# Selective-scan recurrence of a decoder block: two pairs of states added by GpSimd, and the two output steps of a unit placed behind different scans

## The chip, the cores and the metric

The kernel runs on one core of a Trainium2 chip, as one launch, with float32 inputs and outputs. The metric is the device time of that launch in microseconds. PE is TensorE (matrix multiply), PEld its weight load, DVE is VectorE, ACT is ScalarE, POOL is GpSimd, SP is SyncE, which only issues DMAs here.

## The reference

The layer is a state-space layer (selective scan), then cross attention, then a mixture of four experts. Only the first part is touched. With B = 8 sequences, L = 224 steps, 1024 inner channels and 16 states:

```python
dt = jax.nn.softplus(dt_low @ W_dt + b_dt)
A = -jnp.exp(A_log)
def step(h, inp):
    dt_t, B_t, C_t, x_t = inp
    dA = jnp.exp(A * dt_t[..., None])
    h = h * dA + (x_t * dt_t)[..., None] * B_t[:, None, :]
    y = jnp.einsum('bdn,bn->bd', h, C_t)
    return (h, y)
_, ys = jax.lax.scan(step, h0, xs)
y = ys.swapaxes(0, 1) + xb * D
out = y * silu(z)
```

So for every channel, 16 states run over time; each step's output is the sum over the states of h times C, plus D times the input xb, all times the gate silu(z).

## The kernel before

The kernel has four stages, one after the other: input products and step sizes (`mamba_in`), the recurrence (`state_space`), attention, experts. `state_space` is the function that is changed. In the profiled execution its scans start between 321.9 and 979.9 us.

It works in 64 units u. A unit is one sequence (b = u // 8) and one block of 128 channels (u % 8), the channels on the partitions. The 224 steps are cut into 4 segments of 56, k = 0 to 3. One scan instruction of VectorE runs over the 16 states of one segment, each state's 56 steps with two steps ahead of them that carry the state over (16 x 58 = 928 elements).

What each engine does for a unit, in the order of its queue:

- ScalarE: 16 decays exp(A dt) (line 901), one unit ahead of the scans, then pieces of the diagonals of the next batch (line 912); also the key and value rows of the context for the attention stage (`keys_values`, lines 873 and 880).
- TensorE: `fill` writes the scan's inputs u B of one segment to PSUM (`ub`, line 1011), two segments ahead, and waits until the scan that used this buffer is done. `sums` adds up h times C over the states, as one product with the identity per state, which accumulates in the PSUM tile `yps` (line 1022; each float32 product shows as two MATMUL rows of the trace). The sums of unit u are spread: states 0 to 3, 4 to 7 and 8 to 11 at segments 1, 2 and 3 of unit u + 1, states 12 to 15 at segment 0 of unit u + 2. Between them stand key products (line 1052) in even units and value products (line 1062) in odd ones. An odd unit has one or two value tiles (`V_TILES`): two in the first half of a batch, one in the second.
- VectorE: for each segment the scan (line 982), and ahead of each scan but the first of a unit a copy of the last states (line 980), which needs the scan before it. Behind scan k = 0 of odd units: the rest of the keys that rounding left, `low_keys` (line 957), which needs ScalarE's key rows. Behind scan k = 2: `outputs(u - 2)`, D times the input added to the sums (line 964), then, once that is done, the product with the gate (line 969).
- GpSimd: for each segment `hc` = h times C (line 846), 896 elements a partition, after its scan. `hc` has two buffers, `h` one of four segments: scan k of a unit waits for product k of the unit before, and the first `sums` of a unit wait for all its four products. At the start of each batch of eight units, ahead of segment 0, it computes the rounding rest of the next context, `low_context` (line 832).
- SyncE issues the loads and stores; the store of a unit's output and the loads of later inputs wait for line 969.

There is no scheduler: the order on each engine is the order written here, and semaphores connect the engines. A wait stops all that is queued behind it on its engine.

Of the kernel before, what the change touches and what calls it, by code (L numbers as in the profile page):

```python
# [9 lines left out]
ALU = mybir.AluOpType  # L10
# [7 lines left out]
B, L, DM = 8, 224, 512  # L18
# [16 lines left out]
NSEG = 4  # L35
# [573 lines left out]
def state_space(nc, A_log, D, ident_in, ident, even, carry, x, W_out, Wq, xb_d, z_d, dt_d, ut_d, bt_d, cs_d, y_d, ctxT_in, Wk, bk, Wv, kh_d, kl_d, v_d, xs_d):  # L609
# [11 lines left out]
    with ctx:  # L621
# [48 lines left out]
            sem(n) for n in ("k_mm", "v_mm", "k_done", "k_split", "v_done", "kh_stored", "kl_stored"))  # L670
        zero_set, zero_stored, carry_loaded = sem("zero_set"), sem("zero_stored"), sem("carry_loaded")
        V_TILES = [(0, 1), (2, 3), (4,), (5,)]
        ZEROS = XS // (2 * P)
        block = ctx.enter_context(nc.Block())

# [139 lines left out]
        @block.gpsimd  # L815
        def _(pool):
            nc.gpsimd.memset(decay[:].rearrange("p a s n t -> p (a s n) t")[:, :, 0:2], 0.0).then_inc(edge_zeroed, 1)
            nc.gpsimd.memset(zero[:], 0.0).then_inc(zero_set, 1)
            nc.gpsimd.memset(diag[1].bitcast(F32), 0.0).then_inc(diag_zeroed[1], 1)
            pool.wait_ge(diag_zeroed[0], 1)  # L820
            pool.wait_ge(mask_loaded, 48)
            pool.wait_ge(bt_loaded[0], 96)
            for s in range(1, FA, 4):
                at = diagonal(s)
                ins = nc.gpsimd.tensor_scalar(diag[0][:, at, :, s], bt[0][:, at].bitcast(F32), mask[:, s:s + 1], None, ALU.mult)
            ins.then_inc(first_diag, 1)

            def low_context(b):
                pool.wait_ge(ctx_high, b + 1)
                if b >= 1:  # L830
                    pool.wait_ge(v_mm, NC * b)
                nc.gpsimd.tensor_tensor(cxl[:, :, 0:CTX], cxT, cxh[:, :, 0:CTX].bitcast(F32), ALU.subtract).then_inc(ctx_split, 1)

            for u in range(UNITS):
                b = u // CC
                if u % CC == 0 and b >= 1:
                    low_context(b)
                if u % CC == 0:
                    pool.wait_ge(c_loaded[b % 2], 16 * (b // 2 + 1))
                if u == 1:  # L840
                    pool.wait_ge(w_split, 2)
                if u >= 2:
                    pool.wait_ge(sum_done, u - 1)
                for k in range(NSEG):
                    pool.wait_ge(scan_done, NSEG * u + k + 1)
                    nc.gpsimd.tensor_tensor(hc[:, u % 2, k], h[:, k, :, 2:SLOT], Cc[b % 2][:, k], ALU.mult).then_inc(hc_done, 1)  # L846
                    if u == 0 and k == 0:
                        low_context(0)

        @block.scalar  # L850
        def _(act):
# [81 lines left out]
        def _(dve):  # L933
# [18 lines left out]
            def low_keys(u):  # L952
                b, q = u // CC, u % CC // 2
                dve.wait_ge(k_done, KC * b + q + 1)
                if KC * b + q >= 1:
                    dve.wait_ge(kl_stored, 16 * (KC * b + q))
                nc.vector.scalar_tensor_tensor(out=kl[:], in0=kvps[:, :, 0:EVEN], scalar=bkc[:, q:q + 1], in1=kh[:].bitcast(F32),
                                               op0=ALU.add, op1=ALU.subtract).then_inc(k_split, 1)

            def outputs(u):  # L960
                dve.wait_ge(late_loaded[u % 2], 32 * (u // 2 + 1))
                dve.wait_ge(sum_done, u + 1)
                acc = yps[:, u % 2, 0:L]
                nc.vector.scalar_tensor_tensor(out=acc, in0=late[:, u % 2, 0], scalar=Dv[:, u % CC:u % CC + 1],
                                               in1=acc, op0=ALU.mult, op1=ALU.add).then_inc(y1_done, 1)
                if u >= 2:
                    dve.wait_ge(y_stored[u % 2], 16 * (u // 2))
                dve.wait_ge(y1_done, u + 1)
                nc.vector.tensor_tensor(y[:, u % 2], acc, late[:, u % 2, 1], ALU.mult).then_inc(y_done, 1)

            for u in range(UNITS):
                dve.wait_ge(decay_done, u + 1)
                for k in range(NSEG):
                    s = NSEG * u + k
                    dve.wait_ge(fill_done, s + 1)
                    if u >= 1:
                        dve.wait_ge(hc_done, s - NSEG + 1)
                    if k >= 1:
                        dve.wait_ge(scan_done, s)
                        nc.vector.tensor_copy(slots(s)[:, :, 1], h[:, k - 1, :, SLOT - 1]).then_inc(carry_done, 1)  # L980
                        dve.wait_ge(carry_done, (NSEG - 1) * u + k)
                    nc.vector.tensor_tensor_scan(h[:, k].rearrange("p n t -> p (n t)"),  # L982
                                                 decay[:, u % 2, k].rearrange("p n t -> p (n t)"),
                                                 ub[:, s % 2, AT:AT + NS * SLOT], 0.0, ALU.mult, ALU.add).then_inc(scan_done, 1)
                    if u == 0 and k < 2:
                        low_weights(k)
                    if k == 0 and u % 2 == 1:
                        low_keys(u - 1)
                    if k == 2 and u >= 2:
                        outputs(u - 2)  # L990
            for u in (UNITS - 2, UNITS - 1):
                outputs(u)

        @block.tensor
        def _(pe):
# [17 lines left out]
                                           diag[b % 2][:, 2 * k + half, first:end, 0:width], start=True, stop=True)  # L1013
                ins.then_inc(fill_done, 1)

            def sums(u, states):
                if states[0] == 0:
                    pe.wait_ge(hc_done, NSEG * (u + 1))
                    if u >= 2:
                        pe.wait_ge(y_done, u - 1)  # L1020
                for n in states:
                    ins = nc.tensor.matmul(yps[:, u % 2, 0:L], ident[:], hc[:, u % 2, :, n], start=(n == 0), stop=(n == NS - 1))  # L1022
                if states[-1] == NS - 1:
                    ins.then_inc(sum_done, 1)

            def last_sums(u):
# [43 lines left out]
            for u in range(UNITS):  # L1070
                for k in range(NSEG):
                    if u == 0 and k in (1, 2):
                        idle_products(nc, kvps[:, 0], ident, 1)
                    if k == 0 and u >= 2:
                        sums(u - 2, range(12, NS))
                    if k >= 1 and u >= 1:
                        sums(u - 1, range(4 * k - 4, 4 * k))
                    if k >= 1 and u >= 1:
                        keys_values(u, k - 1)
                    if k == 3 and u == 0:  # L1080
                        for third in range(3):
                            keys_values(u, third)
                    if NSEG * u + k + 2 < NSEG * UNITS:
                        fill(NSEG * u + k + 2)
            sums(UNITS - 2, range(12, NS))
            last_sums(UNITS - 1)
    return sems

# [1419 lines left out]
```

## Time and profile before

| | us |
|---|---|
| median of three runs | 2545.77 |
| lowest, highest | 2536.87, 2549.82 |
| profiled execution, first to last instruction | 2540.2 |
| scans in it, first to last start | 321.9 to 979.9 |

The page lists the busy time of each engine over the span, which is a mean over four very different stages. For a change in one stage the busy time by stretch, the waits and the order of time in a few units say more. In these views a row's first number is the start in us, the second its length, then engine, line, operation, the tile written and the tiles read, and how many equal instructions the row merges; a note in brackets tells how long the engine was idle before and whom it waited for. Rows of the time order that merge several instructions give the time from the first start to the last end. The end of a matmul is modelled, so the distance from one group's start to the next one's is the better measure of TensorE's time.

### The profile page before, as it was taken

To read this page: it belongs to the slowest core of one execution; us is meant where nothing else is said; L and a number is where in the kernel's file an instruction comes from. 1 tells how busy PE (TensorE), PEld (TensorE's weight loads), DVE (VectorE), ACT (ScalarE), POOL (GpSimd) and SP (SyncE) were. 2 spreads that over 40 slices of the span, in tenths; PEclk is the share of its full clock that TensorE was granted. 3 is DMA by queue.
4 is the path that set the end of the run, shared out by engine and by line. 5 is a ranking of instruction groups with operands and counts; after the bars stand their busy time and mean duration, and the time that the engine had idled before them with its cause. 6 is when DMAs were issued, how large, how long until landed. Compare 5 with 4: busy or idle time off the path is not lost. (4 is left out here: it accounts for less than half of the span.)

```text
span 2540.2 us, 39842 instructions
## 1 busy us (share of the span) xinstructions
PE 2405.3 (95%) x14548; PEld 2011.0 (79%) x14548; DVE 1474.3 (58%) x2060; ACT 1231.9 (48%) x2663; POOL 1345.6 (53%) x960
## 2 busy tenths in 40 slices
PE   6999899999999999978999999898999999999997
PEld 5867589999999996546667766765889998999996
DVE  7804599999999995446666766663532232212312
ACT  4335387778777763324544454432532332323332
POOL 2413378878887784255566566652180070007586
PEclk9999999999999999989999999989999999999999
DMA  4326776667765665365465545631540040002323
GB/s 114 121 82 208 242 224 205 182 184 215 207 191 176 207 201 144 115 154 133 103 143 135 136 120 126 141 109 38 197 144 35 33 158 21 33 17 99 105 75 111
DMA packets 233850, 341.96 MB, mean 135 GB/s; under 512 B 35199, under 2 KB 161799, under 8 KB 232661
## 3 DMA queue, kind: packets, MB, share of 16 engines
q1 hardware_dynamic: 214981, 286.22, 39.8%
q0 software_dynamic: 14624, 50.40, 6.3%
q10 hardware_dynamic: 4080, 3.18, 0.5%
q8 instruction: 98, 1.61, 0.3%
q14 instruction: 67, 0.55, 0.1%
HBM read 212.08 MB, written 127.65 MB: 134 GB/s over the span
## 5 line engine op out<-in xcount | busy, mean ns | idle before, releaser
L982 DVE TENSOR_TENSOR_SCAN s_h<-s_decay,s_ub 128x928 f32<-128x928 f32 x256 | 527.3, 2080 | 7.7 <-PE s_ub L1011 1.1
L1022 PE MATMUL s_yps<-s_hc,identity 128*128 128x224 f32 x2016 | 424.2, 353 | 1.4 <-POOL s_hc L846 1.0
L2251 DVE TENSOR_TENSOR e_hl<-e_ps,e_hh 128x256 fp32r<-128x256 f32 x256 | 108.0, 424 | 485.6 <-ACT e_ps L2328 485.6
L901 ACT ACTIVATE s_decay<-s_dt,s_A 128x224 f32<-128x224 f32 x1024 | 388.0, 472 | 0.0
L1368 DVE TENSOR_REDUCE t_nmax<-t_ps 112x1 fp32r<-112x752 f32 x256 | 240.3, 939 | 233.6 <-PE t_ps L1694 233.2
L1022 PEld LDWEIGHTS s_yps<-s_hc,identity 128*128 128x128 f32 x2016 | 362.5, 190 | 3.4 <-POOL s_hc L846 3.0
L2327 ACT ACTIVATE e_hh<-e_ps,e_b 128x256 fp32r<-128x256 f32 x256 | 121.9, 476 | 483.4 <-PE e_ps L2364 483.0
L1325 POOL TENSOR_TENSOR t_part<-t_pT 125x672 f32<-125x672 f32 x128 | 206.9, 1617 | 263.1 <-ACT t_pT L1599 260.8
L1599 ACT ACTIVATE t_pT<-t_ps 125x448 f32<-125x448 f32 x384 | 180.9, 545 | 254.3 <-PE t_ps L1720 254.1
L846 POOL TENSOR_TENSOR s_hc<-s_h,carry 128x896 f32<-128x896 f32 x128 | 248.2, 1950 | 72.9 <-DVE s_h L982 48.4
L846 POOL TENSOR_TENSOR s_hc<-s_h,s_Cc 128x896 f32<-128x896 f32 x128 | 248.1, 1948 | 68.4 <-DVE s_h L982 49.8
L2104 POOL TENSOR_TENSOR e_w1h<-carry,e_one 128x2048 fp32r<-128x2048 f32 x12 | 43.3, 3610 | 351.8 <-PE e_ps L2364 351.7
L1694 PE MATMUL t_ps<-t_k,t_q 96*112 96x376 f32 x512 | 187.3, 448 | 33.3 <-DVE t_nmax L1368 23.6
L2364 PE MATMUL e_ps<-e_xTh,e_w1l 128*128 128x256 f32 x768 | 215.3, 280 | 0.0
L2363 PE MATMUL e_ps<-e_xTl,e_w1h 128*128 128x256 f32 x768 | 215.2, 280 | 0.0
L2362 PE MATMUL e_ps<-e_xTh,e_w1h 128*128 128x256 f32 x768 | 214.9, 280 | 0.0
L2362 PE MATMUL e_ps<-e_w2h,e_hh 128*128 128x512 f32 x512 | 205.5, 401 | 0.0
L2364 PE MATMUL e_ps<-e_w2h,e_hl 128*128 128x512 f32 x512 | 201.8, 394 | 0.0
L2363 PE MATMUL e_ps<-e_w2l,e_hh 128*128 128x512 f32 x512 | 201.6, 394 | 0.0
L1694 PEld LDWEIGHTS t_ps<-t_k,t_q 96*112 96x112 f32 x512 | 84.7, 184 | 102.6 <-issue 57.8
L2362 PEld LDWEIGHTS e_ps<-e_xTh,e_w1h 128*128 128x128 f32 x768 | 144.4, 188 | 6.8
L2363 PEld LDWEIGHTS e_ps<-e_xTl,e_w1h 128*128 128x128 f32 x768 | 144.2, 188 | 6.6
(265 smaller groups left out, 5103.9 us busy)
## 6 DMA issues: line engine op xcount, KB each, us to landing
s_ut<-ut_d SPq DMA_DIRECT2D x192, 128.0 KB, 3.3
carry<-in_L_ffn_We POOLq DMA_DIRECT2D x24, 1024.0 KB, 5.8
t_k<-kh_d SPq DMA_DIRECT2D x64, 375.0 KB, 6.3
xs_d<-s_zero SPq DMA_DIRECT2D x30, 512.0 KB, 4.0
ut_d<-a_x SPq DMA_DIRECT2D x31, 448.0 KB, 5.6
kh_d<-s_kh SPq DMA_DIRECT2D x32, 375.0 KB, 2.7
kl_d<-s_kl SPq DMA_DIRECT2D x32, 375.0 KB, 3.2
v_d<-s_v SPq DMA_DIRECT2D x48, 250.0 KB
```

What stands on the lines that cost most here:

```text
L846: nc.gpsimd.tensor_tensor(hc[:, u % 2, k], h[:, k, :, 2:SLOT], Cc[b % 2][:, k], ALU.mult).then_inc(hc_done, 1)
L901: ins = nc.scalar.activation(decay[:, u % 2, :, n, 2:SLOT], dts[:, u % 2].rearrange("p (s t) -> p s t", s=NSEG), ACT.Exp, scale=A[:, u % C ...
L982: nc.vector.tensor_tensor_scan(h[:, k].rearrange("p n t -> p (n t)"), decay[:, u % 2, k].rearrange("p n t -> p (n t)"), ub[:, s % 2, AT:AT ...
L1022: ins = nc.tensor.matmul(yps[:, u % 2, 0:L], ident[:], hc[:, u % 2, :, n], start=(n == 0), stop=(n == NS - 1))
L1325: nc.gpsimd.tensor_tensor(part[:], p[:, 0:3], p[:, 3:6], ALU.add).then_inc(sum_step, 1)
L1368: nc.vector.tensor_reduce(nmax[:, u, h:h + 1], ps[0:TT, 0:2, 0:EVEN], AX.XY, ALU.max, negate=True).then_inc(max_done, 1)
L1599: nc.scalar.activation(pT[:, g % PT, 2 * i:2 * i + 2], ps[0:CT, TURN_BANK + i, 0:2 * L].rearrange("p (i t) -> p i t", i=2), ACT.Exp).then_ ...
L1694: ins = nc.tensor.matmul(ps[0:TT, i, 0:EVEN], q3[0:ROWS3, b % 2, h, u * TT:(u + 1) * TT], k3[0:ROWS3, J % 2, h % 4, i * (CTX - EVEN):i * ( ...
L2327: nc.scalar.activation(hh[:, c % RING], hidden_in, ACT.Gelu, bias=bias).then_inc(S["h_high"], 1)
L2362: nc.tensor.matmul(out, sh, mh, start=first, stop=False)
L2363: nc.tensor.matmul(out, sh, ml, start=False, stop=False)
L2364: return nc.tensor.matmul(out, sl, mh, start=False, stop=last)
```

## The change

Two edits, both in `state_space`.

GpSimd adds, after the four products of a unit, states 14 and 15 to states 12 and 13 in `hc`, for all four segments in one instruction in place (4 x 112 elements a partition), for all units but the last. TensorE then sums 14 items in place of 16: four at segment 1, three at segment 2, three at segment 3, and four (states 10, 11 and the two pair sums) at segment 0 of the unit after, where it waits for a new semaphore, `paired`.

VectorE's `outputs` is split in two. `with_inputs(u - 2)` (D times the input) stands behind scan k = 1 and `gated(u - 2)` (times the gate) behind scan k = 2. The last two units run both at the end, as before.

```diff
+        paired = sem("paired")
+        PAIRS = 2
+        ALONE = NS - 2 * PAIRS
+        ITEMS = NS - PAIRS
+        FIRST_OF = (0, 4, 7, 10, 14)
@@ gpsimd, after the four products of unit u
+                if u < UNITS - 1:
+                    pool.wait_ge(hc_done, NSEG * (u + 1))
+                    nc.gpsimd.tensor_tensor(hc[:, u % 2, :, ALONE:ALONE + PAIRS], hc[:, u % 2, :, ALONE:ALONE + PAIRS],
+                                            hc[:, u % 2, :, ALONE + PAIRS:NS], ALU.add).then_inc(paired, 1)
@@ vector
-            def outputs(u):
+            def with_inputs(u):
                 dve.wait_ge(late_loaded[u % 2], 32 * (u // 2 + 1))
                 dve.wait_ge(sum_done, u + 1)
...
+
+            def gated(u):
+                acc = yps[:, u % 2, 0:L]
                 if u >= 2:
                     dve.wait_ge(y_stored[u % 2], 16 * (u // 2))
                 dve.wait_ge(y1_done, u + 1)
...
+                    if k == 1 and u >= 2:
+                        with_inputs(u - 2)
                     if k == 2 and u >= 2:
-                        outputs(u - 2)
+                        gated(u - 2)
@@ tensor
-            def sums(u, states):
-                if states[0] == 0:
+            def sums(u, part):
+                if part == 0:
                     pe.wait_ge(hc_done, NSEG * (u + 1))
                     if u >= 2:
                         pe.wait_ge(y_done, u - 1)
-                for n in states:
-                    ins = nc.tensor.matmul(yps[:, u % 2, 0:L], ident[:], hc[:, u % 2, :, n], start=(n == 0), stop=(n == NS - 1))
-                if states[-1] == NS - 1:
+                if part == 3:
+                    pe.wait_ge(paired, u + 1)
+                for n in range(FIRST_OF[part], FIRST_OF[part + 1]):
+                    ins = nc.tensor.matmul(yps[:, u % 2, 0:L], ident[:], hc[:, u % 2, :, n], start=(n == 0), stop=(n == ITEMS - 1))
+                if part == 3:
                     ins.then_inc(sum_done, 1)
...
-                        sums(u - 2, range(12, NS))
+                        sums(u - 2, 3)
                     if k >= 1 and u >= 1:
-                        sums(u - 1, range(4 * k - 4, 4 * k))
+                        sums(u - 1, k - 1)
```

On VectorE, one odd unit and the first scan of the next, before (scans are the rows that write `s_h`; 128x928 x2 is k3 and k0 of the next unit):

```order
L982 SCALAR_TENSOR_TENSOR s_h<-s_decay,s_ub 128x928 x2
L957 SCALAR_TENSOR_TENSOR s_kl<-s_kvps,s_bkc,s_kh 128x752
L980 COPY s_ub<-s_h 128x16
L982 SCALAR_TENSOR_TENSOR s_h<-s_decay,s_ub 128x928
L980 COPY s_ub<-s_h 128x16
L982 SCALAR_TENSOR_TENSOR s_h<-s_decay,s_ub 128x928
L964 SCALAR_TENSOR_TENSOR s_yps<-s_late,s_D,s_yps 128x224
L969 TENSOR_TENSOR s_y<-s_yps,s_late 128x224
L980 COPY s_ub<-s_h 128x16
L982 SCALAR_TENSOR_TENSOR s_h<-s_decay,s_ub 128x928 x2
```

and the same place with the change:

```order
L994 SCALAR_TENSOR_TENSOR s_h<-s_decay,s_ub 128x928 x2
L966 SCALAR_TENSOR_TENSOR s_kl<-s_kvps,s_bkc,s_kh 128x752
L992 COPY s_ub<-s_h 128x16
L994 SCALAR_TENSOR_TENSOR s_h<-s_decay,s_ub 128x928
L973 SCALAR_TENSOR_TENSOR s_yps<-s_late,s_D,s_yps 128x224
L992 COPY s_ub<-s_h 128x16
L994 SCALAR_TENSOR_TENSOR s_h<-s_decay,s_ub 128x928
L981 TENSOR_TENSOR s_y<-s_yps,s_late 128x224
L992 COPY s_ub<-s_h 128x16
L994 SCALAR_TENSOR_TENSOR s_h<-s_decay,s_ub 128x928 x2
```

The instruction that writes `s_yps` moved ahead by a copy and a scan; the number of rows is the same.

On GpSimd, from the first unit over the start of the second batch, before (`s_hc` are the products, `s_cxl` the rounding rest of a context):

```order
L846 TENSOR_TENSOR s_hc<-s_h,carry 128x896
L832 TENSOR_TENSOR s_cxl<-carry,s_cxh 128x2x750
L846 TENSOR_TENSOR s_hc<-s_h,carry 128x896 x31
L832 TENSOR_TENSOR s_cxl<-carry,s_cxh 128x2x750
L846 TENSOR_TENSOR s_hc<-s_h,s_Cc 128x896 x32
```

and with the change, from the last unit of the first batch into the second:

```order
L851 TENSOR_TENSOR s_hc<-s_h,carry 128x896 x4
L856 TENSOR_TENSOR s_hc<-s_hc 128x4x112
L837 TENSOR_TENSOR s_cxl<-carry,s_cxh 128x2x750
L851 TENSOR_TENSOR s_hc<-s_h,s_Cc 128x896 x4
L856 TENSOR_TENSOR s_hc<-s_hc 128x4x112
```

An addition now ends each run of four products, and at the start of a batch it stands ahead of the context's rest.

On TensorE, from segment 2 of an odd unit with two value tiles to segment 0 of the next, before:

```order
L1022 MATMUL s_yps<-s_hc,identity 128x224 x4
L1062 MATMUL s_kvps<-s_wvl,s_cxh 125x512 x4
L1011 MATMUL s_ub<-s_even,s_ut 128x9x30
L1011 MATMUL s_ub<-s_even,s_ut 128x7x30
L1011 MATMUL s_ub<-s_even,s_ut 128x8x28 x2
L1022 MATMUL s_yps<-s_hc,identity 128x224 x4
L1062 MATMUL s_kvps<-s_wvh,s_cxl 125x512 x4
```

and with the change:

```order
L1039 MATMUL s_yps<-s_hc,identity 128x224 x3
L1079 MATMUL s_kvps<-s_wvl,s_cxh 125x512 x4
L1026 MATMUL s_ub<-s_even,s_ut 128x9x30
L1026 MATMUL s_ub<-s_even,s_ut 128x7x30
L1026 MATMUL s_ub<-s_even,s_ut 128x8x28 x2
L1039 MATMUL s_yps<-s_hc,identity 128x224 x3
L1079 MATMUL s_kvps<-s_wvh,s_cxl 125x512 x4
```

Two of the four groups of sums have three items in place of four.

## Rows read from the trace of the kernel before

**Rows 1.** The page's part 1: busy us (share of span) and instructions.

```profile
PE 2405.3 (95%) x14548; PEld 2011.0 (79%) x14548; DVE 1474.3 (58%) x2060; ACT 1231.9 (48%) x2663; POOL 1345.6 (53%) x960
```

**Rows 2.** Busy time by stretch: length, five engines, TensorE clock, DMA share, GB/s.

```profile
738.00:820.00 82.00, 81.03 (x469) 77.47 (x468) 78.73 (x77) 65.04 (x169) 64.88 (x34) 1.00 0.66 195
...
1100.00:1200.00 100.00, 84.13 (x553) 59.95 (x554) 54.92 (x80) 36.30 (x71) 52.60 (x54) 0.90 0.53 126
```

**Rows 3.** Waits, 320 to 992 us (us, times, longest); then durations, min/median/max ns.

```profile
POOL s_hc L846 <- DVE s_h L982: 98.2, 143, 1.1
...
PEld s_ub L1011 <- DVE s_h L982: 25.7, 34, 2.5
PE s_ub L1011 <- DVE s_h L982: 10.3, 26, 1.8
...
PEld s_yps L1022 <- POOL s_hc L846: 3.0, 8, 1.2
...
DVE s_kl L957 <- ACT s_kh L873: 1.7, 2, 1.2
...
DVE s_h L982 <- PE s_ub L1011: 1.1, 1, 1.1
...
L982 DVE TENSOR_TENSOR_SCAN s_h<-s_decay,s_ub x256: 2060/2086/2089, 321.9 to 979.9; 128x928 f32<-128x928 f32 x128
...
L846 POOL TENSOR_TENSOR s_hc<-s_h,carry x128: 1932/1947/1982, 325.7 to 899.9; 128x896 f32<-128x896 f32 x128
```

**Rows 4.** VectorE in order of time, k1 to k3 of an even unit.

```profile
717.26 2.09 DVE L982 TENSOR_TENSOR_SCAN s_h<-s_decay,s_ub 128x928 f32<-128x928 f32 x1
719.48 0.19 DVE L980 COPY s_ub<-s_h 128x16 f32<-128x16 f32 x1
719.71 2.09 DVE L982 TENSOR_TENSOR_SCAN s_h<-s_decay,s_ub 128x928 f32<-128x928 f32 x1
721.71 0.43 DVE L964 SCALAR_TENSOR_TENSOR s_yps<-s_late,s_D,s_yps 128x224 f32<-128x224 f32 x1
722.24 0.39 DVE L969 TENSOR_TENSOR s_y<-s_yps,s_late 128x224 f32<-128x224 f32 x1
722.55 0.18 DVE L980 COPY s_ub<-s_h 128x16 f32<-128x16 f32 x1
722.76 4.07 DVE L982 TENSOR_TENSOR_SCAN s_h<-s_decay,s_ub 128x928 f32<-128x928 f32 x2
```

**Rows 5.** VectorE and GpSimd in order of time, start of a batch.

```profile
733.35 4.07 DVE L982 TENSOR_TENSOR_SCAN s_h<-s_decay,s_ub 128x928 f32<-128x928 f32 x2
...
735.52 1.95 POOL L846 TENSOR_TENSOR s_hc<-s_h,carry 128x896 f32<-128x896 f32 x1 [1.12 <-DVE s_h L982]
737.41 3.15 POOL L832 TENSOR_TENSOR s_cxl<-carry,s_cxh 128x1500 fp32r<-128x1500 f32 x1
740.51 9.58 POOL L846 TENSOR_TENSOR s_hc<-s_h,s_Cc 128x896 f32<-128x896 f32 x5
...
743.27 4.06 DVE L982 TENSOR_TENSOR_SCAN s_h<-s_decay,s_ub 128x928 f32<-128x928 f32 x2
```

**Rows 6.** TensorE, VectorE and ScalarE in order of time, the pair behind it.

```profile
748.25 1.78 PE L1022 MATMUL s_yps<-s_hc,identity 128*128 128x224 f32 x8
749.70 1.25 PE L1062 MATMUL s_kvps<-s_wvh,s_cxh 128*125 128x512 f32 x4
...
757.07 1.68 PE L1022 MATMUL s_yps<-s_hc,identity 128*128 128x224 f32 x8
758.43 0.79 PE L1011 MATMUL s_ub<-s_diag,s_ut 96*128 96x270 f32 x4
...
769.03 1.30 PE L1022 MATMUL s_yps<-s_hc,identity 128*128 128x224 f32 x6
...
753.86 4.07 DVE L982 TENSOR_TENSOR_SCAN s_h<-s_decay,s_ub 128x928 f32<-128x928 f32 x2
...
763.79 4.07 DVE L982 TENSOR_TENSOR_SCAN s_h<-s_decay,s_ub 128x928 f32<-128x928 f32 x2
767.77 0.98 DVE L957 SCALAR_TENSOR_TENSOR s_kl<-s_kvps,s_bkc,s_kh 128x752 fp32r<-128x752 f32 x1
...
766.79 0.89 ACT L873 ACTIVATE s_kh<-s_kvps,s_bkc 128x752 fp32r<-128x752 f32 x1 [1.80 <-PE s_kvps L1052]
...
728.85 0.80 PE L1062 MATMUL s_kvps<-s_wvh,s_cxh 128*125 128x512 f32 x2
```

**Rows 7.** GpSimd in order of time, dependent sums of the attention stage.

```profile
1254.90 1.62 POOL L1325 TENSOR_TENSOR t_part<-t_pT 125x672 f32<-125x672 f32 x1 [4.28 <-ACT t_pT L1599]
1256.60 0.66 POOL L1327 TENSOR_TENSOR t_part<-t_part 125x224 f32<-125x224 f32 x1
```

More of the change, by code:

```diff
@@ L988, in _ @@
                         low_keys(u - 1)
+                    if k == 1 and u >= 2:
+                        with_inputs(u - 2)
                     if k == 2 and u >= 2:
-                        outputs(u - 2)
+                        gated(u - 2)
             for u in (UNITS - 2, UNITS - 1):
-                outputs(u)
+                with_inputs(u)
+                gated(u)
         @block.tensor
@@ L1084, in _ @@
                         fill(NSEG * u + k + 2)
-            sums(UNITS - 2, range(12, NS))
+            sums(UNITS - 2, 3)
             last_sums(UNITS - 1)
```

## The prediction, made before the changed kernel ran

> **What bounds the kernel now.** I read four views. First the page: TensorE is busy 95% of the whole span, VectorE 58%, GpSimd 53% [rows 1]. These shares are averages over four stages and say nothing about the stage that is edited, so the second view is the busy time by stretch. In one batch of the recurrence, from 738 to 820 us, TensorE is busy for 81.03 of 82 us and VectorE for 78.73, GpSimd for 64.88 and ScalarE for 65.04 [rows 2]. TensorE looks like the bound. But it is busy with work that overlaps, and the third view corrects the impression: over the whole recurrence VectorE's scans waited once for TensorE, for 1.1 us, and its key subtractions twice for ScalarE, 1.7 us together, while TensorE's fills waited for VectorE 34 times (25.7 us) and GpSimd waited for VectorE 143 times (98.2 us) [rows 3]. Everybody waits for VectorE and VectorE for nobody. The fourth view, VectorE's own order of time, shows that its queue has no hole larger than the delay between dependent instructions [rows 4].
>
> A unit (128 channels of one sequence) is four scans. I call its segments k0 to k3. An even unit's k3 starts at 743.27 and the next even unit's at 763.79 us [rows 5, 6], so a pair of units takes 20.52 us. 32 pairs make 657 us of the span of 2540.2. TensorE is close behind: in the same pair it starts the first sums at 748.25 and those of the next pair at 769.03 us, 20.78 us without a wait [rows 6]. So it even loses 0.26 us per such pair on VectorE, and regains it in the pairs whose value tile count is one: there its value products are two matmuls (0.80 us) where the others have four (1.25 us) [rows 6], three times per unit, 3 x 0.45 = 1.35 us less, 19.43 us.
>
> **What VectorE gains.** Two instructions are pulled apart and none is added. In the present order, from the start of scan k1 to that of k3: scan k1 at 717.26, copy of the last states 719.48, scan k2 719.71, D times input 721.71, gate 722.24, copy 722.55, scan k3 722.76: 5.50 us [rows 4]. Three of the gaps are what I need. An instruction that waits for nothing new starts before the end of its forerunner: D times input starts 2.00 us after its scan, which lasts 2.09; the copy behind the gate starts 0.08 before the gate's end (722.24 + 0.39 = 722.63, copy 722.55). An instruction that needs the one ahead of it starts later than its end: the copy behind a scan by 0.13 (717.26 + 2.09 = 719.35, copy 719.48), the gate behind D times input by 0.10 (721.71 + 0.43 = 722.14, gate 722.24). From copy to scan it is 0.21. In the new order each of the two instructions fills the 0.13 behind a scan, and neither waits for the other any more. Scan k1 to k2: 2.00 + (0.43 - 0.08) + 0.21 = 2.56 in place of 2.45. Scan k2 to k3: 2.00 + (0.39 - 0.08) + 0.21 = 2.52 in place of 3.05. The sum is 5.08 for 5.50: 0.42 us, of which the first step costs 0.11 and the second gives 0.53. Both ends of this term: if the overlap of 0.08 did not come at the two new places it would be 0.26, and it can't exceed 0.42. I take 0.41. The instructions stand in the units 2 to 63, 62 times: **25.4 us** (16 to 26).
>
> Is the input of D times input there, one scan earlier? It needs the sums of the unit two back, and they now close at k0 of this unit. In a unit behind a two-tile value unit, the last four states' matmuls run from 757.07 to 758.75 us [rows 6]; the unit began at 753.86 + 1.98 = 755.84 and the instruction would stand 2.45 + 2.00 later, at 760.29. That is 1.5 us to spare. Without it the wait would stand ahead of the copy and scan k2, and so cost its whole length.
>
> **What TensorE loses.** Two of 16 states are no longer multiplied, in the parts at k2 and k3. Four states occupy TensorE from 757.07 to the next item at 758.43 [rows 6], 0.34 us a state; so 0.68 us a unit, 63 times, 43 us. None of it is on the path that sets the end, as TensorE is not what VectorE waits for. Its worth is as cover: the pair falls from 20.78 to 20.78 - 1.36 = 19.42 us, under VectorE's new 20.52 - 0.82 = 19.70. Without it TensorE would set 20.78 in the half of the pairs that have two tiles. The nearest point is the key subtraction: ScalarE's key rows ended at 766.79 + 0.89 = 767.68 and the subtraction started at 767.77 [rows 6], 0.09 us later. TensorE comes 1.36 earlier and VectorE 0.82, so that becomes 0.63.
>
> **What GpSimd gets.** One addition of 448 elements per partition for each of 63 units. No row has this form. Below it: 224 elements, 0.66 us [rows 7]. Above it: 896 elements, 1.95 us [rows 3]. The step between the two is (1.95 - 0.66) / 672 = 1.92 ns an element, and so 0.66 + 224 x 0.00192 = 1.09 us. A dependent instruction on GpSimd starts 0.08 behind (1254.90 + 1.62 = 1256.52, next 1256.60) [rows 7], and the next, free one 0.04 to 0.05 ahead of the end (737.41 + 3.15 = 740.56, next 740.51) [rows 5]. Hence 1.12 to 1.18 us in the queue; I take **1.18**.
>
> In an ordinary unit this is hidden. Product k3 starts 0.08 behind its scan (733.35 + 2.09 = 735.44, product 735.52) [rows 5] and the addition follows it, so product k0 of the next unit starts 1.2 us later than it could. The products behind it are 1.91 us apart when nothing holds them (740.51, five in 9.58) [rows 5], scans 2.4 to 3.1: by k3 GpSimd is back at its scan. Scans need only the product of the same segment one unit back, and TensorE's first sums need product k3. A batch of eight units needs 32 x 1.91 + 3.1 + 8 x 1.18 = 73.6 us of GpSimd, of VectorE 4 x 19.70 = 78.8; GpSimd would set the pace only from 1.8 us an addition.
>
> At the start of a batch it is not hidden. There the rounding rest of the next context (3.15 us) stands between product k3 and product k0, and the addition goes ahead of it. Already now GpSimd runs its next products without a pause: the fourth ends at 740.51 + 3 x 1.91 + 1.95 = 748.19, and TensorE's first sums of that unit start at 748.25 [rows 5, 6], one of the eight times that they waited for GpSimd, 3.0 us together [rows 3]. From there TensorE runs without a wait to the key products 18.5 us on, ScalarE ends the key rows at 767.68, and VectorE takes them at 767.77. Now count both ways: the key rows come 1.18 us later through GpSimd and 1.36 earlier through the sums, 0.18 earlier in all. VectorE comes to its key subtraction three times 0.41 = 1.23 us earlier (the units of batch position 0, 1 and 2). The 0.09 to spare become 0.09 + 0.18 - 1.23 = -0.96: a new stall of 0.96 us, once in each of seven later batches, **6.7 us**. Behind that instruction stand the copy and scan k1, all of VectorE. The pair behind it gains 19.70 - 19.42 = 0.28 and has no stall; on the way some fills come up to 0.4 us late, which is part of the same 0.96. With an addition of 0.66 us (0.70 in the queue) the stall is 0.48, 3.4 us; with one of 1.95 it is 1.8, 12.3 us. It can't be below nothing.
>
> **The sum.** -25.4 + 6.7 = -18.7 us. On the profiled execution's span: 2540.2 - 18.7 = 2521.5. The median of the three runs is 2545.8, 5.6 above that span, and they go from 2536.9 to 2549.8; I carry the difference over to the median: **2527**.
>
> The scans overlap GpSimd's products nearly everywhere and last 2.060 to 2.089 us in all 256 cases, the products 1.932 to 1.982 [rows 3]; so I let 63 more additions change the length of nothing else.
>
> **Rivals.** (1) *VectorE's gaps don't depend on the order.* Then the two instructions cost what they cost now wherever they stand, the unit keeps its length, the key rows keep 0.27 us to spare, and nothing changes: 2546. Against it are the two kinds of gap in one unit, -0.08 and -0.09 without a new wait, +0.10 and +0.13 with one [rows 4]. The Trainium skill, VectorE: DVE Perf Modes, section "The DRAIN you can't avoid", says that a semaphore between two instructions costs nothing extra; by it this rival would be right. These rows disagree with it.
>
> (2) *TensorE becomes the bound.* Its margin is only 0.28 us a pair. If half of the 1.36 us came off, the pair would stand at 20.10, 0.40 over VectorE, in 16 pairs: 6.4 us back, 2533. For it: the fills and value products are packed without a wait. Against it: 0.34 us a state is read from the sums' own pitch.
>
> (3) *Slower than before: the granted clock falls.* In the recurrence it is 1.00, the 2.4 GHz level, where TensorE hardly stops; from 1100 to 1200 us, where it was busy for 84.13 of 100 us, the mean was 0.90, part of the time at 1.2 GHz [rows 2]. The change gives TensorE its first regular waits: 0.28 us a two-tile pair and 19.70 - (19.42 - 1.35) = 1.63 in the others. At 0.90 the two-tile pair takes 19.42 / 0.90 = 21.6 us, 1.9 over VectorE, and the others 20.1, 0.4 over: 16 x 1.9 + 16 x 0.4 = 37 us, net +18: 2564. It turns the sign from 0.93 on, where 16 x 1.17 us eat up the 18.7. Against it: the one-tile pairs have such waits today (20.52 - 19.43 = 1.09 us) and the clock is 1.00 through them.
>
> (4) *The stall of each batch is small or absent*, because the addition is cheap: 3.4 us or less of the 6.7, 2524 or below.
>
> **Chances.** The forecast 0.60, rival 4 0.10, rival 2 0.12, rival 1 0.07, rival 3 0.06, a costly addition or something unseen 0.05. A measurement of this kernel tells a change from none at about 0.5%, 12.7 us, that is below 2533. Faster by more: 0.53 of the forecast's 0.60, all of rival 4, a third of rival 2: 0.67. Within: 0.23. Slower: rival 3 and the unseen, 0.10. The range goes from 2516 (the largest VectorE term, the cheapest addition, and some 4 us for the spread of runs) to 2543 (the VectorE term at its low end of 16 with the dearest addition's 12.3 is 2542): rivals 1 and 3 are left out.
>
> **What would show it.** VectorE's scan k1 to k2 at 2.56 and k2 to k3 at 2.52 us, the copy 0.08 ahead of the end of what stands before it. A pair 19.70 us apart at k3. The addition 1.09 us. In seven batches, once each, the key subtraction of the fourth unit waiting for ScalarE's key rows, with fills a little late ahead of it, 0.96 us together; TensorE's wait for product k3 there 1.2 us longer. TensorE's waits for VectorE up from 36 us to more, at a granted clock of 1.00. I am wrong if VectorE waits in ordinary units for sums, fills or keys, if the addition takes over 1.8 us, or if the clock falls.

## The result and the profile after

| | before | changed |
|---|---|---|
| median, us (5 runs each) | 2546.11 | 2525.20 |
| lowest to highest | 2536.87 to 2556.33 | 2524.49 to 2526.95 |
| ratio, 95% interval | | 0.9921, 0.9900 to 0.9942 |
| span of the profiled execution | 2540.2 | 2524.3 |
| first to last start of a scan | 321.9 to 979.9: 658.0 | 324.7 to 965.4: 640.7 |

The forecast was 2527, the measured median is 2525.2. The change takes 21 us off, with an interval of 15 to 25. The profiled executions differ by 15.9 us, the recurrence in them by 17.3; what stands ahead of it happened to be 2.8 us longer in the later profile (first scan at 324.7 for 321.9).

VectorE's order of time in the changed kernel, from scan k1 of an even unit to k3 and on to k3 of the next even unit (the counterpart of [rows 4]):

```profile
705.68 4.07 DVE L994 TENSOR_TENSOR_SCAN s_h<-s_decay,s_ub 128x928 f32<-128x928 f32 x2
...
710.10 2.09 DVE L994 TENSOR_TENSOR_SCAN s_h<-s_decay,s_ub 128x928 f32<-128x928 f32 x1
712.10 0.43 DVE L973 SCALAR_TENSOR_TENSOR s_yps<-s_late,s_D,s_yps 128x224 f32<-128x224 f32 x1
712.44 0.18 DVE L992 COPY s_ub<-s_h 128x16 f32<-128x16 f32 x1
712.66 2.09 DVE L994 TENSOR_TENSOR_SCAN s_h<-s_decay,s_ub 128x928 f32<-128x928 f32 x1
714.66 0.37 DVE L981 TENSOR_TENSOR s_y<-s_yps,s_late 128x224 f32<-128x224 f32 x1
714.95 0.18 DVE L992 COPY s_ub<-s_h 128x16 f32<-128x16 f32 x1
715.16 4.06 DVE L994 TENSOR_TENSOR_SCAN s_h<-s_decay,s_ub 128x928 f32<-128x928 f32 x2
...
725.30 4.07 DVE L994 TENSOR_TENSOR_SCAN s_h<-s_decay,s_ub 128x928 f32<-128x928 f32 x2
```

Scan k1 to k2 is 2.56 us and k2 to k3 is 2.50, 5.06 for 5.50 before. A pair of units is 725.30 - 705.68 = 19.62 us where it was 20.52.

The waits from 320 to 980 us (the counterpart of [rows 3]; total us, times, longest), and the durations of addition and gate (min/median/max, ns):

```profile
POOL s_hc L851 <- DVE s_h L994: 40.6, 75, 0.6
PEld s_ub L1026 <- DVE s_h L994: 31.0, 49, 2.4
PEld s_yps L1039 <- POOL s_hc L851: 15.3, 8, 2.0
PE s_yps L1039 <- POOL s_hc L851: 13.8, 8, 1.8
...
DVE s_ub L992 <- PE s_ub L1026: 7.1, 10, 1.5
...
POOL s_hc L851 <- PE s_yps L1039: 4.2, 9, 1.1
...
DVE s_kl L966 <- ACT s_kh L882: 3.1, 8, 0.8
DVE s_h L994 <- PE s_ub L1026: 3.0, 4, 2.2
...
L856 POOL TENSOR_TENSOR s_hc<-s_hc x63: 1133/1143/1157, 340.5 to 959.5; 128x448 f32<-128x448 f32 x63
...
L981 DVE TENSOR_TENSOR s_y<-s_yps,s_late x64: 365/366/392, 354.2 to 975.8; 128x224 f32<-128x224 f32 x64
```

VectorE, which before waited only in the first units, now waits for TensorE's fills and for ScalarE's key rows at every batch start. All these waits but those of the first units lie in the first half of a batch. GpSimd waits for VectorE 40.6 us in place of 98.2, and for TensorE's sums 4.2 us in place of the 37.9 of this row of the kernel before:

```profile
POOL s_hc L846 <- PE s_yps L1022: 37.9, 48, 1.5
```

It spends 91.3 us less on these two waits: room for 63 additions of 1.14 us, 72 us, in a stage that is 17 us shorter. TensorE waits for GpSimd 1.76 to 1.81 us at each of the seven later batch starts. Before, that wait was too short to have a note in TensorE's order of time (at 748.25 in [rows 6]).

Where a batch starts (the counterpart of [rows 5, 6]), in order of time on GpSimd, TensorE, ScalarE and VectorE:

```profile
729.49 1.15 POOL L856 TENSOR_TENSOR s_hc<-s_hc 128x448 f32<-128x448 f32 x1
730.59 3.16 POOL L837 TENSOR_TENSOR s_cxl<-carry,s_cxh 128x1500 fp32r<-128x1500 f32 x1
733.71 7.67 POOL L851 TENSOR_TENSOR s_hc<-s_h,s_Cc 128x896 f32<-128x896 f32 x4
...
741.43 1.78 PE L1039 MATMUL s_yps<-s_hc,identity 128*128 128x224 f32 x8 [1.81 <-POOL s_hc L851]
742.89 1.25 PE L1079 MATMUL s_kvps<-s_wvh,s_cxh 128*125 128x512 f32 x4
...
758.46 0.89 ACT L882 ACTIVATE s_kh<-s_kvps,s_bkc 128x752 fp32r<-128x752 f32 x1 [1.05 <-PE s_kvps L1069]
...
749.71 0.19 DVE L992 COPY s_ub<-s_h 128x16 f32<-128x16 f32 x1 [0.40 <-PE s_ub L1026]
...
759.39 1.00 DVE L966 SCALAR_TENSOR_TENSOR s_kl<-s_kvps,s_bkc,s_kh 128x752 fp32r<-128x752 f32 x1 [0.34 <-ACT s_kh L882]
```

The four products end at 733.71 + 7.67 = 741.38, TensorE starts its sums at 741.43 after 1.81 us of idleness, ScalarE ends the key rows at 758.46 + 0.89 = 759.35 and VectorE takes them at 759.39, after waiting 0.34 us, and 0.40 and some smaller pieces for fills on the way. A note in brackets is the idle time ahead of its row. Between the contexts' rests at two batch starts (line 837) there are 79.5 us in an undisturbed batch: 4 x 19.62 = 78.5 and 1.0 of stall.

But three of the seven such distances are longer. The row of line 837 at four batch starts that follow each other, in GpSimd's order of time:

```profile
409.36 3.15 POOL L837 TENSOR_TENSOR s_cxl<-carry,s_cxh 128x1500 fp32r<-128x1500 f32 x1
...
488.86 3.14 POOL L837 TENSOR_TENSOR s_cxl<-carry,s_cxh 128x1500 fp32r<-128x1500 f32 x1
...
568.32 3.16 POOL L837 TENSOR_TENSOR s_cxl<-carry,s_cxh 128x1500 fp32r<-128x1500 f32 x1
...
649.51 3.15 POOL L837 TENSOR_TENSOR s_cxl<-carry,s_cxh 128x1500 fp32r<-128x1500 f32 x1
```

79.5, 79.5 and then 81.2 us. In the long batch the first sums after the wait take 3.06 us for 1.78, and VectorE's copy waits 1.50 us for a fill. The mean granted clock is 1.00 up to the sums and 0.57 in the 4 us from their start (in the two windows below: length, busy of the five engines, clock, DMA share, GB/s):

```profile
579.16 3.06 PE L1039 MATMUL s_yps<-s_hc,identity 128*128 128x224 f32 x8 [1.81 <-POOL s_hc L851]
...
584.02 0.19 DVE L992 COPY s_ub<-s_h 128x16 f32<-128x16 f32 x1 [1.50 <-PE s_ub L1026]
```

```profile
570.00:579.00 9.00, 7.36 (x45) 6.71 (x43) 8.92 (x8) 8.77 (x25) 9.00 (x5) 1.00 0.72 211
579.00:583.00 4.00, 3.84 (x11) 3.39 (x12) 3.49 (x5) 4.00 (x12) 3.92 (x4) 0.57 0.95 311
```

TensorE stood still for 1.8 us at each of the seven batch starts, and behind three of them (sums at 579.16, 660.32 and 820.95 us) it then ran for a while at the lower of its two levels, 1.2 GHz. That costs 81.1 - 79.5 = 1.6 us each time.

### The profile page after: what moved, and what is told of

The parts are those of the page before. It is cut to its first block and busy times, and to the rows that moved or that the text cites. A ratio compares the mean times of both kernels' runs of the same rounds, so it can differ in the third digit from the quotient of the medians.

```text
span 2524.3 us, 39402 instructions
## 1 busy us (share of the span) xinstructions
PE 2371.5 (94%) x14296; PEld 1965.9 (78%) x14296; DVE 1461.9 (58%) x2060; ACT 1232.0 (49%) x2663; POOL 1412.6 (56%) x1023
## 5 line engine op out<-in xcount | busy, mean ns | idle before, releaser
L1039 PE MATMUL s_yps<-s_hc,identity 128*128 128x224 f32 x1764 | 379.1, 355 | 13.8 <-POOL s_hc L851 13.8
L1039 PEld LDWEIGHTS s_yps<-s_hc,identity 128*128 128x128 f32 x1764 | 316.3, 191 | 16.1 <-POOL s_hc L851 15.3
```

## Experiments

The theory after the result: (a) VectorE sets the pace, and the new order saves 0.44 us in each of 62 units; (b) the pair sums bring nothing themselves, they keep TensorE out of VectorE's way; (c) their price is paid once a batch, where addition and context's rest stand in line on GpSimd, and comes out at the key rows three units later; (d) the longer idle time that this gives TensorE makes its clock fall now and then. The rivals are the opposites: TensorE's sums were on the path; the gain comes from doing the output step earlier; the batch's loss is TensorE's own lag; the clock falls for another reason. The runs were made in series, each with runs of the kernel before in it, whose median went from 2541.9 to 2547.6 us; so each run is given with its ratio to the kernel before in its own series. What I call the recurrence's length is the time from the first start of a scan to the last. The distance between batches is the start to start distance of the context's rest, and free of what other stages do.

### The order of VectorE alone

```diff
+                    if k == 1 and u >= 2:
+                        with_inputs(u - 2)
                     if k == 2 and u >= 2:
-                        outputs(u - 2)
+                        gated(u - 2)
```

> Only the half of the change on VectorE: D times the input behind scan k1, the gate behind scan k2; GpSimd adds nothing and TensorE sums all 16 states. Theory (the order frees VectorE, the pair sums only keep TensorE out of its way): VectorE's k1 to k3 becomes 5.06 us for 5.50, but TensorE needs 20.78 us for a pair of units with two value tiles against VectorE's 19.6, so VectorE waits for key rows or fills by about 1.2 us in each of 16 such pairs, 19 us of the 28 it wins: about 8 us under before (2538). Rival A (TensorE has slack enough and the pair sums are not needed): 25 to 28 us under before (2519). Rival B (VectorE's gaps don't depend on the order): no change.

Measured: 2541.0 us, ratio 0.9963 (0.9944 to 0.9983); 81.2 us a batch. VectorE in order of time, around the first two-tile pair of a batch:

```profile
595.96 0.19 DVE L983 COPY s_ub<-s_h 128x16 f32<-128x16 f32 x1 [0.51 <-PE s_ub L1017]
606.39 1.00 DVE L957 SCALAR_TENSOR_TENSOR s_kl<-s_kvps,s_bkc,s_kh 128x752 fp32r<-128x752 f32 x1 [0.98 <-ACT s_kh L873]
...
610.08 2.09 DVE L985 TENSOR_TENSOR_SCAN s_h<-s_decay,s_ub 128x928 f32<-128x928 f32 x1
612.09 0.36 DVE L972 TENSOR_TENSOR s_y<-s_yps,s_late 128x224 f32<-128x224 f32 x1
612.37 0.18 DVE L983 COPY s_ub<-s_h 128x16 f32<-128x16 f32 x1
612.59 4.07 DVE L985 TENSOR_TENSOR_SCAN s_h<-s_decay,s_ub 128x928 f32<-128x928 f32 x2
...
627.08 1.00 DVE L957 SCALAR_TENSOR_TENSOR s_kl<-s_kvps,s_bkc,s_kh 128x752 fp32r<-128x752 f32 x1 [0.95 <-ACT s_kh L873]
```

The shorter unit is there (k2 to k3: 612.59 - 610.08 = 2.51), and VectorE waits it away: 0.98 us at the first key rows of the batch, 0.95 at the second, some 0.7 for fills. 81.2 is 78.5 + 2.7. Of 27 us some 9 remain by the ratio; the recurrence is 651.6 us, 6.4 below before. Both rivals fall.

### The pair sums alone

```diff
-                    if k == 1 and u >= 2:
-                        with_inputs(u - 2)
                     if k == 2 and u >= 2:
+                        with_inputs(u - 2)
                         gated(u - 2)
```

> Only the half of the change on GpSimd and TensorE: the additions and 14 sums in place of 16; D times the input and the gate both behind scan k2 as before. Theory (VectorE sets the pace and TensorE's work is only cover): VectorE's pair of units stays at 20.52 us; the two early waits for key rows (1.7 us) go, the key rows of each batch keep 0.27 us to spare: 0 to 2 us under before (2544), a few more us above that if the clock falls in the longer wait at a batch start. Rival (TensorE's sums are on the path): 0.68 us for each of 63 units, up to 43 us under before.

Measured: 2541.1 us, ratio 0.9980 (0.9961 to 0.9999); 82.06 us a batch, 82.17 before; scans from 323.9 to 980.6 us, 656.7 for 658.0. TensorE does 43 us less and the recurrence is 1.3 us shorter. The two early waits for key rows did not both go, as I had expected; one of 1.6 us is left. In the recurrence the two halves thus bring 6.4 and 1.3 us alone and 17.3 together (some 9, 5 and 21 us in the medians): most of the gain comes only where both are there.

The row at a batch start shows something else, TensorE's wait for product k3:

```profile
504.30 1.78 PE L1038 MATMUL s_yps<-s_hc,identity 128*128 128x224 f32 x8 [1.31 <-POOL s_hc L851]
```

With the additions alone it is 1.31 to 1.33 us at all seven batch starts, with the order alone 0.43 to 0.47, and with both 1.8; only with both does the clock fall.

### Both steps behind scan k1

```diff
                     if k == 1 and u >= 2:
                         with_inputs(u - 2)
-                    if k == 2 and u >= 2:
                         gated(u - 2)
```

> The changed kernel with both steps, D times the input and the gate, behind scan k1: one scan earlier than before, but next to each other again. Theory (the gain comes from keeping the dependent pair apart and from filling two gaps behind scans): VectorE's k1 to k3 is 5.50 us again and the time is that of pairs alone, 0 to 2 us under before. Rival (the gain comes from doing the step earlier, by freeing the sums' tile or the output's store sooner): at least half of the gain stays, 8 us or more under before.

Measured: 2544.8 us, ratio 0.9989 (0.9973 to 1.0004); 82.2 us a batch. VectorE in order of time:

```profile
654.53 2.09 DVE L994 TENSOR_TENSOR_SCAN s_h<-s_decay,s_ub 128x928 f32<-128x928 f32 x1
656.53 0.43 DVE L973 SCALAR_TENSOR_TENSOR s_yps<-s_late,s_D,s_yps 128x224 f32<-128x224 f32 x1
657.07 0.39 DVE L981 TENSOR_TENSOR s_y<-s_yps,s_late 128x224 f32<-128x224 f32 x1
657.38 0.18 DVE L992 COPY s_ub<-s_h 128x16 f32<-128x16 f32 x1
657.59 2.09 DVE L994 TENSOR_TENSOR_SCAN s_h<-s_decay,s_ub 128x928 f32<-128x928 f32 x1
```

The pair is next to each other again, the 0.11 us between them is back (656.96 to 657.07), the gate takes 0.39 for 0.36, the gap behind scan k2 is open, and the whole gain is gone. Doing the step earlier is worth nothing; what counts is that the two stand apart, each behind a scan of its own. How much of the 0.44 us comes from parting the two and how much from filling the gap behind scan k2, this run does not tell apart. The Trainium skill, VectorE: DVE Perf Modes, section "The DRAIN you can't avoid", holds that a semaphore between two instructions costs nothing extra, on the measure of a chain of eight copies. Taken as a rule for this kernel, it would make this order as fast as the changed one; the traces disagree by 0.44 us a unit.

### No addition in the last unit of a batch

```diff
-                if u < UNITS - 1:
+                if u % CC != CC - 1:
                     pool.wait_ge(hc_done, NSEG * (u + 1))
...
+                alone = u % CC == CC - 1
+                bounds, items = ((0, 4, 8, 12, 16), NS) if alone else (FIRST_OF, ITEMS)
+                if part == 3 and not alone:
+                    pe.wait_ge(paired, u + 1 - u // CC)
```

> The changed kernel, but the last unit of each batch gets no addition and 16 sums, so that no addition stands ahead of the context's rest. Theory (in the changed kernel each of seven batches loses 1.0 us because product k3 comes 1.1 us later, and three of them 1.65 us more because TensorE's clock is at half after its 1.8 us wait there): product k3 comes as early as before, TensorE waits under 1 us, the clock stays at 1.00, VectorE has no wait: 7 + 5 = 12 us under the changed kernel (2513). Rival (the loss comes from elsewhere in the batch, such as TensorE's lag in two-tile units): no gain, or a loss of up to 4 us since TensorE has 0.68 us more in that unit.

Measured: 2521.9 us, ratio 0.9896 (0.9870 to 0.9922). Every distance behind the first (78.2) is 78.6 us, that is 4 x 19.62 = 78.5 and 0.1. GpSimd and TensorE in order of time at a batch start of the repeated run below, with no addition ahead of line 837, and a wait too short to have a note in brackets:

```profile
563.07 1.94 POOL L851 TENSOR_TENSOR s_hc<-s_h,carry 128x896 f32<-128x896 f32 x1 [0.57 <-DVE s_h L994]
564.99 3.14 POOL L837 TENSOR_TENSOR s_cxl<-carry,s_cxh 128x1500 fp32r<-128x1500 f32 x1
568.10 7.64 POOL L851 TENSOR_TENSOR s_hc<-s_h,s_Cc 128x896 f32<-128x896 f32 x4
...
575.79 1.78 PE L1041 MATMUL s_yps<-s_hc,identity 128*128 128x224 f32 x8
```

The recurrence is 630.5 us, 10.2 below the changed kernel, but the span of 2519.4 is only 4.9 below, and the median 9 us above the 2513 that I had expected. So both were run again, side by side:

> The changed kernel itself once more, as the yardstick of this series. About 2525 us, 0.992 of before. If the half-clock stretches of the first series (three of seven batch starts) are a matter of chance, their number may differ here, with 1.6 us for each; if they are fixed by the program, they are the same three.

> The kernel without the addition in the last unit of a batch, once more, beside the changed kernel on the same chip. In the first series its recurrence was 10.2 us shorter than the changed kernel's, but the attention stage of that profile 9 us longer. Theory (the attention stage's length varies from run to run with TensorE's clock and has nothing to do with the edit): 8 to 12 us under the changed kernel in the medians. Rival (the shorter recurrence is paid back at the start of attention): 5 us or less.

Measured: the changed kernel 2530.4 us, ratio 0.9918 (0.9895 to 0.9941), this one 2518.7, ratio 0.9872 (0.9848 to 0.9895): 11.7 us between the medians, as the theory has it, though their intervals touch. The recurrences are 641.6 and 630.2 us. In the changed kernel the sums take 2.2 to 2.4 us behind three of the seven waits again, but not the same three: the third, fifth and seventh of the later batch starts, where it was the third, fourth and sixth. So the places are not fixed by the program, and what picks them no run here shows. (c) stands: without the addition ahead of the context's rest both the stall and the half-clock stretches are gone, and this kernel has the lowest median of all that were run.

### Idle products in TensorE's wait

The wait for the gate's end two units back moves ahead of the idle products, the wait for product k3 behind them:

```diff
+                    if u % CC == 0 and u >= CC:
+                        for _ in range(6):
+                            nc.tensor.matmul(yps[:, u % 2, 256:384], ident[:], ident[:], start=True, stop=True)
                     pe.wait_ge(hc_done, NSEG * (u + 1))
```

> The changed kernel, with six idle products with the identity (128 columns each) on TensorE at the start of each later batch, put into unused columns of the sums' bank ahead of the wait for product k3; their result is used nowhere. Theory (TensorE's clock falls because the engine stood idle for 1.8 us there): the wait becomes 0.6 us, the clock stays at 1.00 in the whole recurrence, all seven batches are 79.5 us apart, and the 3 x 1.6 us are gone: 3 to 6 us under the changed kernel. Rival (the clock falls for another reason, such as the load of the work that follows): half-clock stretches stay, the time too.

Measured: 2524.7 us, ratio 0.9906 (0.9881 to 0.9931), beside 2530.4 for the changed kernel in the same series; the intervals overlap, the trace is sharper. All seven distances are 79.5 us, and the recurrence is 636.4 us, 4.3 and 5.2 below the two profiles of the changed kernel. TensorE in order of time and a window:

```profile
578.19 1.51 PE L1038 MATMUL s_yps<-identity 128*128 128x128 f32 x12
580.11 1.78 PE L1043 MATMUL s_yps<-s_hc,identity 128*128 128x224 f32 x8 [0.42 <-POOL s_hc L852]
```

```profile
580.00:600.00 20.00, 19.89 (x116) 19.34 (x117) 18.92 (x20) 15.68 (x42) 19.61 (x13) 1.00 0.90 268
```

The sums start just as late (10.8 us behind the start of the context's rest, as in the changed kernel), the work behind is the same, and the clock stays at 1.00 at all seven places, against six falls in fourteen in the two profiles of the changed kernel: it was the idleness.

### A second addition at the end of a batch

```diff
+                    if u % CC == CC - 1:
+                        pool.wait_ge(paired, u + 1)
+                        nc.gpsimd.tensor_tensor(hc[:, u % 2, :, ALONE + PAIRS:NS], hc[:, u % 2, :, ALONE:ALONE + PAIRS],
+                                                hc[:, u % 2, :, ALONE + PAIRS:NS], ALU.add).then_inc(second_add, 1)
```

> The changed kernel, with a second addition (of the same size, its result used nowhere) in the last unit of each batch. Theory (what stands ahead of the context's rest goes one to one onto the key rows three units on): product k3 comes 1.2 us later again, TensorE's wait there grows from 1.8 to 3.0 us, and each of seven batches from 79.5 to 80.7 us, plus 1.6 us wherever the clock falls, which should now be in more batches than three: 9 to 17 us over the changed kernel (2534 to 2542). Rival (GpSimd is hidden there and the loss has another cause): no change, within 3 us.

Measured: 2542.0 us, ratio 0.9978 (0.9958 to 0.9998). The first distance is 80.7 us, the others are 82.2 to 82.4 (one of 83.6): 79.5 + 1.2 of addition + 1.6 of clock. The first sums after the wait at one batch start, in TensorE's order of time:

```profile
422.13 3.24 PE L1044 MATMUL s_yps<-s_hc,identity 128*128 128x224 f32 x8 [2.75 <-POOL s_hc L852]
```

The wait is 2.75 us and the sums behind it take 2.3 to 3.4 us for 1.78, now at all seven batch starts. Seven instructions of 1.15 us that compute nothing needed take back 12 us by the medians of the series, and by the recurrence of 658.0 us all 16 to 17 that the change had won there.

### Two sizes

```diff
# every unit: a second addition, which paired waits for
+                    pool.wait_ge(first_add, u + 1)
+                    nc.gpsimd.tensor_tensor(hc[:, u % 2, :, ALONE + PAIRS:NS], hc[:, u % 2, :, ALONE:ALONE + PAIRS],
+                                            hc[:, u % 2, :, ALONE + PAIRS:NS], ALU.add).then_inc(paired, 1)
```

> The changed kernel, with the addition done twice in every unit but the last (the second one's result is used nowhere). It measures the point from which GpSimd sets the pace. Per batch GpSimd needs 32 x 1.91 + 3.1 + 8 x 2.4 = 83.4 us, VectorE 78.5. Theory (GpSimd is hidden only up to 1.8 us per unit): GpSimd sets the pace in the whole recurrence, batches are 83.4 us apart in place of 79.5 to 81.1, some 25 us over the changed kernel and a few over before (2550 to 2560). Rival (each unit has slack enough, only batch starts count): as the doubled addition at batch ends alone, 82.3 us, 2542.

Measured: 2547.0 us, ratio 1.0011 (0.9992 to 1.0029). The distances behind the first (82.7) are 83.6 us and more (two of 84.2 and 84.7), where 83.4 was worked out: GpSimd is the bound, and waits for scans only three times, 1.2 us together. The rival's 82.3 falls. The recurrence is 667.4 us, 9.4 above before; the time is 3 us under the range that I had given, the ratio again that of before.

```diff
-        PAIRS = 2
+        PAIRS = 1
-        FIRST_OF = (0, 4, 7, 10, 14)
+        FIRST_OF = (0, 4, 8, 11, 15)
```

> The changed kernel with one pair of states in place of two: an addition of 224 elements, 15 items to sum (4, 4, 3, 4). It measures TensorE's margin. Theory (TensorE needs 20.78 less 0.34 us for each of two items per pair of units, 20.1, against VectorE's 19.62 in two-tile pairs, and the addition costs 0.70 us in GpSimd's queue): each batch waits 1.28 us at the first two-tile pair and 0.48 at the second, 80.2 us apart, with no half clock: 5 to 7 us over the changed kernel's undisturbed batches, about even with it in all. Rival (TensorE has slack, the smaller addition at batch starts wins): under 79.5 us a batch.

Measured: 2527.5 us, ratio 0.9922 (0.9899 to 0.9945); distances of 80.0 to 80.1 us behind the first (79.3), the addition 0.66 us. VectorE's waits in one batch, in order of time:

```profile
510.10 0.19 DVE L992 COPY s_ub<-s_h 128x16 f32<-128x16 f32 x1 [0.39 <-PE s_ub L1026]
520.15 1.00 DVE L966 SCALAR_TENSOR_TENSOR s_kl<-s_kvps,s_bkc,s_kh 128x752 fp32r<-128x752 f32 x1 [0.60 <-ACT s_kh L882]
540.06 1.00 DVE L966 SCALAR_TENSOR_TENSOR s_kl<-s_kvps,s_bkc,s_kh 128x752 fp32r<-128x752 f32 x1 [0.17 <-ACT s_kh L882]
```

The wait at the second key rows, 0.17 us, is the one that two pairs avoid: TensorE's margin is real and thin; I had expected 0.48. TensorE's wait for product k3 is 1.17 to 1.19 us here, with no fall of the clock at any of the seven batch starts. The longer undisturbed batch and the clock that never falls cancel (the recurrence is 640.8 us, for 640.7 and 641.6), and one pair is as good as two.

## Why the prediction was right, and where it was not

- **VectorE is the bound of the stage.** Right. 43 us less on TensorE were worth 1.3 us of recurrence.
- **The order saves 0.41 us in 62 units, 25.4 us.** Right in kind, a little small: 5.06 for 5.50, and 0.45 by the pair (20.52 to 19.62, halved), 27.5 us at 0.44 to 0.45. All gaps came as read off. What was missing is that the gate itself takes 0.366 us in place of 0.392 [rows 4] where it waits for nothing new.
- **D times input has its sums in time, one scan earlier.** Right, it never waited but in the last two units.
- **The pair sums are cover; without them TensorE sets 20.78 us in two-tile pairs.** Right, shown by the order alone, where two thirds of the gain or more were waited away.
- **The addition takes 1.09 us, 1.18 in the queue.** 1.14, and 1.2. Hidden in ordinary units: right; the limit of 1.8 us fits with GpSimd as the bound at 2.4.
- **A new stall of 0.96 us in each of seven batches, at the key rows of the fourth unit, with fills up to 0.4 us late ahead of it.** Right to the place and the size: 1.0 us, 0.34 of it at the key rows and the rest at the fills. It is the step that one can easily miss, since it comes out on VectorE three units after its cause on GpSimd.
- **The clock stays at 1.00 in the recurrence.** Wrong. I looked for new idle time in the ordinary pairs, and named the longer wait for product k3 as a thing to see, without asking what it would do in one piece. It was also longer than forecast: I had put the addition's 1.2 us on it, which the run with the pair sums alone bears out (1.31), but not the further 0.5 us that came with the new order. The 1.8 us in one piece brought the clock down in three of seven batches and cost 1.6 us each time, 4.9 us. Rival 3 was thus true at three batch starts and not in the steady state, where the idle time came in pieces.
- **The sum.** 27.5 gained, 7 and 4.9 lost, 0.8 won at the early key rows (1.65 us of waits became 0.85): -16.4 against -17.3 in the traces and -18.7 forecast. The clock's cost, which was missing, was half made up by the larger term of VectorE. The medians' difference, 20.9, has 15 to 25 as its interval, so it can't tell these sums apart; the trace of the stage can. That the median came within 2 us of 2527 is luck: it fell by 3.6 us more than the recurrence did, and in the second series the same kernel took 2530.4.

## What to carry to other kernels

On an engine that is never idle by its waits, look at the gaps between dependent neighbours: an independent instruction between the two cost its own length less the gap here. A stage's gain holds only up to the next engine's pitch, so work both out before choosing one edit. And ask of every instruction that is added to a "free" engine where that engine's queue is longest; that one place may cost more than all the others, directly and, if TensorE waits in one piece, through its clock.

## What I had not expected of the hardware

- TensorE's clock after a wait of one piece at the later batch starts, with the sums and value products behind it: after 0.42 to 0.47 us of idleness (idle products, the order alone) and 1.17 to 1.35 us (one pair, pair sums alone, both steps behind scan k1) no fall in 35 batch starts; after 1.73 to 1.81 us three of seven, and three of seven in a second profile; after 2.73 to 2.76 us seven of seven (a second addition at the end of a batch, and again with one in every unit). Each fall showed as sums of 2.0 to 3.4 us for 1.78, and in the changed kernel as 1.6 us on the path.
- The same VectorE instruction takes 0.366 us where it waits for nothing new and 0.392 where it waits for the one ahead of it.
- All that lies outside the recurrence, untouched by any of these edits, took between 1878 and 1895 us in the twelve profiled executions (span less first to last scan). These 17 us are as large as the effect, while the stage's own length is the same to 1 us in two profiles of one kernel. The runs of before go over 20 us; that most of it lies outside the recurrence too is likely, but was not traced.
